# A Macaron block of two quantised FFNs around a selective scan: statistics by accumulator outputs, a shorter set-up for the FFN weight, and a later load of w_out

## The edit

For the second norm (`mid`) and the third (`post`) the sum of a row is taken as an accumulator output of the residual add on VectorE, GpSimd makes minus the mean, and ScalarE squares the centred row with an accumulator output; `bn_stats` and `bn_aggr` stay for the first norm alone. The FFN weight is rounded by writing it to 8-bit floats, a row at a time, as the activations are. `w_out` has a semaphore of its own and is loaded after the first two tiles of x, and VectorE does not wait for the transposed weight any more.

```diff
-X_LOAD, X_STATS, X_RSTD, X_QUANT, X_TRANS, X_EVAC, X_FFN, X_RES, X_RSTD2, X_NORM2, X_STORE, X_TRANS2, X_EVAC2 = (
-    AHEAD + i for i in (0, 2, 3, 4, 8, 9, 10, 13, 14, 15, 16, 16, 17))
+X_LOAD, X_STATS, X_RSTD, X_QUANT, X_TRANS, X_EVAC, X_FFN, X_RES, X_SQUARE, X_RSTD2, X_NORM2, X_STORE, X_TRANS2, X_EVAC2 = (
+    AHEAD + i for i in (0, 2, 3, 4, 8, 9, 10, 13, 14, 14, 15, 16, 16, 17))
-Y_LOAD, Y_OUT, Y_RES, Y_RSTD, Y_QUANT, Y_TRANS, Y_EVAC, Y_FFN, Y_LAST, Y_STORE = (
-    5, 3, 7, 8, 12, 16, 17, 17, 19, 20)
+Y_LOAD, Y_OUT, Y_RES, Y_SQUARE, Y_RSTD, Y_QUANT, Y_TRANS, Y_EVAC, Y_FFN, Y_LAST, Y_STORE = (
+    5, 3, 7, 9, 10, 12, 16, 17, 17, 19, 20)
 @block.sync
-                                 (w_x[:, :, :], w_x_d.rearrange("(c p) n -> p c n", p=P)),
-                                 (w_out[:, :, :], w_out_d.rearrange("(c p) n -> p c n", p=P))):
+                                 (w_x[:, :, :], w_x_d.rearrange("(c p) n -> p c n", p=P))):
...
+                if b == -2 and m == SLOTS - 6:
+                    sp.dma_start(w_out[:, :, :], w_out_d.rearrange("(c p) n -> p c n", p=P)).then_inc(w_out_loaded, 16)
 @block.gpsimd
+                j = tile_starting(m, X_RES, PRE_STEP)
+                if j is not None:
+                    t = nb * TILES + j
+                    pool.wait_ge(mid.dve, t * MID_DVE + RESIDUAL2)
+                    pool.tensor_scalar(mid.minus_mean[:, :], mid.total[:, :], -1.0 / DM, None, ALU.mult)\
+                        .then_inc(mid.pool, 1)
                 j = tile_starting(m, X_RSTD2, PRE_STEP)
...
+                    pool.wait_ge(mid.act, t * MID_ACT + SQUARED2)
+                    inverse_root(mid, MID_POOL, t, VAR_EPS2, 1.0 / DM, LN_EPS, mid.rstd)
...
+                j = tile_starting(m, Y_RES, POST_STEP)
...
+                    pool.tensor_scalar(post.mean, post.total[:, :], -1.0 / DM, None, ALU.mult).then_inc(post.mean_made, 1)
                 j = tile_starting(m, Y_RSTD, POST_STEP)
...
+                    pool.wait_ge(post.squared, t + 1)
 @block.scalar
+                j = tile_starting(m, X_SQUARE, PRE_STEP)
+                if j is not None:
+                    t = nb * TILES + j
+                    act.wait_ge(mid.pool, t * MID_POOL + MINUS_MEAN)
+                    wait(act, trans2, t)
+                    wait(act, conv_dve, nb * CH * CONV_STEPS)
+                    act.activation(mid.xn[:, :], mid.x[:, :], ACT.Square, bias=mid.minus_mean[:, :],
+                                   accum_out=mid.var).then_inc(mid.act, 1)
...
+                    j = tile_starting(m, Y_SQUARE, POST_STEP)
...
+                        act.activation(post.l[:, :], post.x[j % 2][:, :], ACT.Square, bias=post.mean,
+                                       accum_out=post.var).then_inc(post.squared, 1)
 @block.tensor
+                            pe.wait_ge(w_out_loaded, 16)
 @block.vector
-            chain(dve.tensor_scalar(scale, amax, 1.0 / FP6_MAX, Q_EPS, ALU.mult, ALU.max))
+            chain(dve.tensor_scalar(scale, amax, GRID_SCALE / FP6_MAX, GRID_SCALE * Q_EPS, ALU.mult, ALU.max))
             chain(dve.reciprocal(rscale, scale))
-            chain(dve.tensor_tensor(q4, w4, bc(rscale), ALU.mult))
...
-            chain(dve.tensor_tensor(q4, q4, bc(scale), ALU.mult))
+            for r in range(KM):
+                row = zs[0][:, r, :].rearrange("p (n q) -> p n q", q=QB)
+                rounded = per_block((pre, post)[r % 2].q8)
+                chain(dve.tensor_tensor(rounded, row, blocks_of_row(rscale, r), ALU.mult, saturate=False))
+                chain(dve.tensor_tensor(b_all[:, r, :].rearrange("p (n q) -> p n q", q=QB), rounded,
+                                        blocks_of_row(scale, r), ALU.mult))
-            dve.wait_ge(set_act, 2 + KM)
...
                 dve.scalar_tensor_tensor(out=out[:, :], in0=f.bank[:, :], scalar=0.5, in1=x[:, :], op0=ALU.mult,
-                                         op1=ALU.add).then_inc(done, 1)
+                                         op1=ALU.add, accum_out=total).then_inc(done, 1)
...
-                    dve.wait_ge(mid.dve, base + RESIDUAL2)
-                    yield from moments(mid, mid.x, base, STATS2)
...
-                    dve.tensor_tensor(x[:, :], post.bank[:, :], x[:, :], ALU.add).then_inc(post.dve, 1)
+                    dve.scalar_tensor_tensor(out=x[:, :], in0=post.bank[:, :], scalar=1.0, in1=x[:, :], op0=ALU.mult,
+                                             op1=ALU.add, accum_out=post.total[:, :]).then_inc(post.dve, 1)
                     yield
-                    dve.wait_ge(post.dve, base + 1)
-                    yield from moments(post, x, base + 1, STATS)
```

More of the change, by code:

```diff
@@ L35 @@
 LN_EPS, RMS_EPS, Q_EPS = 1e-5, 1e-6, 1e-30
-GRID_MAGIC = 1.5 * 2.0 ** 20
-EXPONENT = 0x7F800000
 GRID_SCALE = 64.0
@@ L69 @@
 PRE_DVE = RSCALE
-RESIDUAL2, STATS2, MOMENTS2 = range(1, 4)
-MID_DVE = MOMENTS2
-POST_DVE = 1 + RSCALE
+MID_DVE = RESIDUAL2 = 1
+POST_RESIDUAL, POST_ABSMAX, POST_RSCALE = range(1, 4)
+POST_DVE = POST_RSCALE
 VAR_EPS, RSTD, SHIFTED, BIASED, SCALE, ROUNDED, DEQUANT = range(1, 8)
 FFN_POOL = DEQUANT
-VAR_EPS2, RSTD2, VAR_RMS, RSTD_RMS, MINUS_MEAN, SHIFT, SHIFT_RMS, GAIN = range(1, 9)
+MINUS_MEAN, VAR_EPS2, RSTD2, VAR_RMS, RSTD_RMS, SHIFT, SHIFT_RMS, GAIN = range(1, 9)
 MID_POOL = GAIN
-NORMED2, RMSED = 1, 2
+SQUARED2, NORMED2, RMSED = 1, 2, 3
+MID_ACT = RMSED
 CONV_STEPS = 3
@@ L95, with __init__ @@
 class Ffn:
-    def __init__(self, sb, sem, name, own_q):
+    def __init__(self, sb, sem, name, own_q, two_pass):
         f32 = mybir.dt.float32
@@ L104, in __init__ @@
         self.qT = sb(f"{name}_qT", [P, KM, P], f32)
-        self.stats = sb(f"{name}_stats", [P, 6], f32)
-        self.mv = sb(f"{name}_mv", [P, 2], f32)
+        if two_pass:
+            self.total = sb(f"{name}_total", [P, 1], f32)
+            self.mean, self.mean_sign = sb(f"{name}_minus_mean", [P, 1], f32)[:, :], 1.0
+            self.var, self.var_scale = sb(f"{name}_squares", [P, 1], f32)[:, :], 1.0 / DM
+            self.mean_made = sem(f"{name}_mean_made")
+            self.squared = sem(f"{name}_squared")
+        else:
+            self.stats = sb(f"{name}_stats", [P, 6], f32)
+            self.mv = sb(f"{name}_mv", [P, 2], f32)
+            self.mean, self.mean_sign = self.mv[:, 0:1], -1.0
+            self.var, self.var_scale = self.mv[:, 1:2], 1.0
         self.ve = sb(f"{name}_ve", [P, 1], f32)
@@ L125, in __init__ @@
         self.x, self.xn = x, xn
-        self.stats = sb("mid_stats", [P, 6], f32)
-        self.mv = sb("mid_mv", [P, 2], f32)
+        self.total = sb("mid_total", [P, 1], f32)
+        self.var = sb("mid_squares", [P, 1], f32)[:, :]
         self.ve = sb("mid_ve", [P, 1], f32)
@@ L141, in build @@
           ffn_w_d, ffn_b_d, out_d):
-    f32, u32 = mybir.dt.float32, mybir.dt.uint32
+    f32 = mybir.dt.float32
     ALU, ACT, AX = mybir.AluOpType, mybir.ActivationFunctionType, mybir.AxisListType
@@ L194, in build @@
         tails = sb("tails", [P, B_SZ, CH, DCONV - 1])
-        pre, post = Ffn(sb, sem, "pre", own_q=True), Ffn(sb, sem, "post", own_q=False)
+        pre, post = Ffn(sb, sem, "pre", own_q=True, two_pass=False), Ffn(sb, sem, "post", own_q=False, two_pass=True)
         mid = SecondNorm(sb, sem, x=w_in[1][:, :, :].rearrange("p k c -> p (k c)"), xn=conv_in[:, DCONV - 1:])
@@ L210, in build @@
         ffn_w_loaded = sem("ffn_w_loaded")
+        w_out_loaded = sem("w_out_loaded")
         x_loaded = [sem(f"x_loaded{i}") for i in range(2)]
@@ L341, in pre_part @@
                     t = nb * TILES + j
-                    wait(sp, mid.act, t * 2 + NORMED2)
+                    wait(sp, mid.act, t * MID_ACT + NORMED2)
                     wait(sp, skip_loaded[j % 2], (nb - 2) * (TILES // 2) * 16)
@@ L349, in pre_part @@
                             wait(sp, mid.pool, (nb + 1) * TILES * MID_POOL)
-                            wait(sp, mid.act, (nb + 1) * TILES * 2)
+                            wait(sp, mid.act, (nb + 1) * TILES * MID_ACT)
                         wait(sp, in_proj, nb * 2 * CH + f - 1)
@@ L418, in _, with inverse_root @@
             pool.memset(reset[:, :], RESET).then_inc(pool_consts, 1)
-            pool.wait_ge(consts_loaded, 10 * 16)
+            pool.wait_ge(consts_loaded, 9 * 16)
             pool.tensor_scalar(half_bias[:, :], half_bias[:, :], 0.5, None, ALU.mult).then_inc(pool_consts, 1)
             pool.wait_ge(pool_consts, 4)
-            def inverse_root(f, steps, t, first, scale, eps, out, moments):
-                wait(pool, f.dve, moments)
+            def inverse_root(f, steps, t, first, scale, eps, out):
                 wait(pool, f.pool, t * steps + first - 1)
-                pool.tensor_scalar(f.ve[:, :], f.mv[:, 1:2], scale, eps, ALU.mult, ALU.add).then_inc(f.pool, 1)
+                pool.tensor_scalar(f.ve[:, :], f.var, scale, eps, ALU.mult, ALU.add).then_inc(f.pool, 1)
                 pool.wait_ge(f.pool, t * steps + first)
@@ L433, in shift @@
```

(89 more changed lines are left out.)

7 lines of the change are left out of this document (2 added, 5 removed).

## What the kernel has to compute

```python
x = x + 0.5 * ffn(layernorm(x))          # pre
x = x + mamba(layernorm(x))              # its first step is an rmsnorm
x = x + 0.5 * ffn(layernorm(x))          # post

def ffn(x):    return dequantised(quantise(x)) @ dequantised(quantise(weight)).T + bias
def mamba(x):
    x_proj, z = split(rmsnorm(x) @ W_in)                 # 1024 channels each
    xc = silu(causal_conv4(x_proj))
    dt, B, C = softplus(...), xc @ W_x                    # 16 states
    h = exp(dt * A) * h + dt * B * xc                     # scan over time
    y = (sum over states of h * C + xc * D) * silu(z)
    return y @ W_out + x
```

## Baseline

| what | before |
|---|---|
| time, median of 3 runs | 4723.4 us (4720.85 to 4727.31) |
| the profiled execution: its own time, its span | 4727.91 us, 4726.0 us |
| VectorE (DVE) busy | 4309.0 us, 91% |
| TensorE (PE) busy, mean granted clock | 4038.2 us, 85%, 0.938 |
| GpSimd (POOL) busy | 3535.3 us, 75% |
| ScalarE (ACT) busy | 2849.1 us, 60% |

### Its profile

One profiled execution on the slowest core, in us unless ns is written; L12 is line 12 of the kernel. 1 busy time (PEld: TensorE's weight loads), 2 busy tenths in 40 slices (PEclk: granted clock), 3 DMA queues, 4 the chain that ended last, 5 costly groups with the idle time before them and its releaser, 6 DMA issues. The chain is left out here.

```text
span 4726.0 us, 37812 instructions
## 1 busy us (share of the span) xinstructions
PE 4038.2 (85%) x9232; PEld 1711.5 (36%) x9232; DVE 4309.0 (91%) x3568; ACT 2849.1 (60%) x5589; POOL 3535.3 (75%) x3290
## 2 busy tenths in 40 slices
PE   3778897988979798897988979898997989979777
PEld 1233343434334343343434334343343434334332
DVE  3499999999999999999999999999999999999995
ACT  1466666666666656666666666666666566666652
POOL 2477868778786877868778786877868777786784
PEclk8889998999989999998999989899998989999899
DMA  2303012120211213012130211212012120211200
GB/s 58 116 21 105 23 38 94 38 102 28 71 62 39 96 34 105 23 38 94 38 105 25 74 59 41 94 36 103 23 38 94 42 102 27 94 38 38 79 18 14
DMA packets 126156, 279.95 MB, mean 59 GB/s; under 512 B 23392, under 2 KB 23392, under 8 KB 125936
## 3 DMA queue, kind: packets, MB, share of 16 engines
q1 hardware_dynamic: 125936, 277.54, 17.3%
HBM read 242.85 MB, written 34.64 MB: 59 GB/s over the span
## 5 line engine op out<-in xcount | busy, mean ns | idle before, releaser
L507 POOL TENSOR_TENSOR bx<-u,b_all 128x1024 f32<-128x1024 f32 x1024 | 2409.6, 2356 | 801.4 <-DVE hs L1090 774.7
L1090 DVE TENSOR_TENSOR_SCAN hs<-hs,bx 128x1024 f32<-128x1024 f32 x1024 | 2342.8, 2288 | 143.6 <-ACT hs L635 82.7
L809 PE MATMUL ys<-prod,ident 128*128 128x512 f32 x4096 | 1967.3, 621 | 286.3 <-DVE prod L1067 233.6
L635 ACT ACTIVATE hs<-dt,neg_a 128x512 f32<-128x512 f32 x2048 | 1331.7, 682 | 33.1
L809 PEld LDWEIGHTS ys<-prod,ident 128*128 128x128 f32 x4096 | 778.3, 196 | 1359.9 <-issue 911.0
L1067 DVE TENSOR_TENSOR prod<-hs,c_all 128x1024 f32<-128x1024 f32 x1024 | 1244.7, 1216 | 22.4 <-issue 7.3
L631 ACT ACTIVATE states<-hs 128x2 f32<-128x2 f32 x1022 | 173.7, 170 | 1157.0 <-DVE prod L1067 1152.9
L773 PE MATMUL xb<-xnT,w_in 128*128 128x512 f32 x1024 | 464.7, 597 | 3.9 <-ACT zs L703 2.1
L773 PE MATMUL pre_bank<-xnT,w_in 128*128 128x512 f32 x1024 | 464.5, 596 | 2.9 <-ACT zs L703 2.9
L773 PE MATMUL post_bank<-w_out,zs 128*128 128x512 f32 x1024 | 460.1, 592 | 3.9 <-DVE zs L1050 1.6
L773 PE MATMUL pre_bank<-ffn_wT,pre_qT 128*128 128x512 f32 x512 | 313.9, 769 | 143.2 <-ACT xnT L682 141.5
(11 more groups left out here) (120 smaller groups left out, 3603.5 us busy)
## 6 DMA issues: line engine op xcount, KB each, us to landing
w_in<-in_L_attn_W_in SPq DMA_DIRECT2D x256, 256.0 KB, 2.6
b_all<-params_d SPq DMA_DIRECT2D x128, 512.0 KB, 7.2
c_all<-params_d SPq DMA_DIRECT2D x128, 512.0 KB, 7.1
pre_x<-in_L_attn_x SPq DMA_DIRECT2D x64, 256.0 KB, 2.8
skip_d<-pre_l SPq DMA_DIRECT2D x64, 256.0 KB, 2.0
post_x<-skip_d SPq DMA_DIRECT2D x64, 256.0 KB, 2.7
out_dram<-post_x SPq DMA_DIRECT2D x64, 256.0 KB, 2.0
dt_raw<-params_d SPq DMA_DIRECT2D x16, 256.0 KB, 3.4
```

The lines of the kernel that those rows point to most:

```text
L507: pool.tensor_tensor(bx[:, (m + 1) % 2, :, :], u[:, k % 2, :].rearrange("p (o t) -> p o t", o=1).to_broadcast((P, 2, BT)), b_all[:, 2 * q: ...
L635: act.activation(hs[:, n % RING, h, :], dt[:, k % 2, :], ACT.Exp, scale=neg_a[:, k, 2 * q + h:2 * q + h + 1]).then_inc(decay_ready, 1)
L809: ins = pe.matmul(ys[:, :], ident[:, :], prod[:, pair % PRODS, h, :], start=i + h == 0, stop=i + h == PAIRS)
L1090: dve.tensor_tensor_scan(hs[:, m % RING, :, :].rearrange("p h t -> p (h t)"), hs[:, m % RING, :, :].rearrange("p h t -> p (h t)"), bx[:, m ...
```

## Measured

Change in run time: +1.5%.

The changed kernel takes 4793.6 us (median of 4 runs, 4791.6 to 4799.9) against 4722.1 us for the kernel before in the same session: a ratio of 1.0151, 95% interval 1.0135 to 1.0167. It is slower by some 71 us, where 94 us less were forecast.

What follows compares the result with a forecast made beforehand. The prediction took VectorE to bound the long middle; 82 us there plus 15 in the set-up minus 3 for opening and drain gave 94 us, 4723 to 4629; it predicted 4630 us, between 4598 and 4672.

Steps and rivals of the forecast that it cites:

- the set-up: Before the first tile's statistics: a new VectorE chain of some 9 us, ending near 16, gains 15 us of the possible 20.
- the sum for the long middle: Steady part: about 103 us of VectorE work goes, a fifth of the gain is lost, 82 us stay.
- VectorE is the limit: Long middle of the run: VectorE, busy 943 of 1000 us, bounds it; about 103 us of its work goes.
- A fifth of the gain to be lost to new waits: Steady part: the statistics' round trip through in-order queues that feed the scan costs a fifth; 82 us stay.
- Its idle third can hold: ScalarE: its idle third can take 128 added passes over 512 columns, roughly 90 us.
- The way to a slower kernel: Round trip delays the next scan by 2 us at each of 128 tiles: 256 us, about 4865 us; slower: 0.06.
- A few tenths: Opening and drain: the longer round trip adds a few tenths to each of four tiles in each, 3 us back.

## Review

### Why the prediction was wrong

The forecast was 94 us less: in the long middle 103 us off VectorE, of which a fifth would be lost to new waits and 82 stay, then 15 us in the set-up, less 3. Measured were 71 us more.

The main cause of the slowdown: GpSimd makes the input `bx` of every scan, takes its instructions in order, and now has to wait in the middle of its work for two hand-overs, the row sum from VectorE and the sum of squares from ScalarE. A kernel with all the added work, in which GpSimd took both sums from the tile before and so waited for neither, took 4697.6 us against 4793.6 us, and its stretch from the first scan to the last was 4460.5 us, as in the kernel before, not 4527.8. With the mean alone taken from the tile before, the stretch was 4498.6 us: 29 us of the 67 belong to the mean, 38 to the squares. With both sums from the tile before, the inverse roots can also start earlier than they did in the kernel before, so that time flatters the change a little.

What failed is the sum for the long middle: the worth of VectorE's time, the price of the new waits, and the added work on the other engines, which was put at nothing. Point by point (a slot is the time of one scan, 64 to a block, and scan n is the scan of slot n):

- "VectorE is the limit" in the steady part, because it is busy 943 of 1000 us, so that 103 us of its work are 103 us of time. This step failed first. With `bn_stats` and `bn_aggr` of both norms simply left out (111 us of instructions, 94 us of VectorE's busy time, since some overlap the next one) and nothing put in their place, the kernel took 4665.1 us against 4705.0 us with them: 40 us, not about 100, and part of the 40 goes with a higher TensorE clock (0.947 against 0.940 in the profiled runs). VectorE waits at fixed slots of every block: in the kernel before, averaged over 12 blocks, 1.24, 1.10 and 1.18 us for GpSimd's `bx` before scans 1, 8 and 15, 2.02 us for a block scale at slot 14, and 1.94, 1.19 and 1.94 us for ScalarE's decays before scans 31, 32 and 39. A slot made shorter just ahead of such a place turns into a longer wait there: without the statistics slot 12 fell by 0.72 us and slot 14 rose by 0.69. The prediction had these waits in its rows, 82.7 us on ScalarE and 59.7 us on GpSimd, and read them as proof that neither engine was far behind, where they marked the places at which VectorE was not the limit. The Trainium skill (Perfetto Trace Analysis, Identifying the Most-Contended Engine) says to take the engine with the highest occupancy first. That rule names the engine here, but not what its time is worth: the run without statistics gives 40 us for 111.
- "A fifth of the gain to be lost to new waits", some 21 us. This is the term with the largest error: the waits for the two sums cost 96 us (4793.6 us against 4697.6 us), more than the 40 us that there were to gain, so the sign turned. 82 us were to stay in the stretch of the scans, and it grew by 67.
- "Its idle third can hold" ScalarE's new passes, so that the added work costs nothing: this failed too. With the sums, the means and the Squares put in but not waited for, the kernel took 4697.6 us, 32 us more than without statistics (39 us in the profiled stretches). Most of that, 2.9 of 3.2 us a block, stands at slots 27 and 30, where VectorE waits for TensorE, and for ScalarE's decays that are themselves held up by TensorE's products: eight matmuls of the last FFN took 6.59 us a block there against 3.70 us without statistics, at a granted clock of 0.54 against 1.00 in the block looked at, which is nearly the lower of TensorE's two levels (1.2 and 2.4 GHz) against the upper. They came behind a wait of 3.22 us for ScalarE, against 2.53 us. With the second norm alone put back, both paces occur in one run: slot 30 took about 4.0 us in the blocks where these matmuls took 3.70 us, and 5.7 us or more in those where they took 5.40 us or more. Why the clock fell in some blocks and not in others is open.
- The way to a slower kernel was named in the prediction, a round trip in in-order queues that delays the next scan by 2 us at each of 128 tiles, and given 6%. The mechanism is what happened; only it does not strike every tile. It strikes where GpSimd's work already ran without a gap up to `bx`: slot 0 (+2.35 us a block), where GpSimd waits for the row sum, and slot 7 (+2.81 us), where the Square stood behind three Silu passes and two table loads of 1.28 us each, and GpSimd waited 2.32 us for it.
- The set-up: 15 us were forecast. With both norms put back and only the set-up, the load of w_out and the dropped wait changed, the kernel took 4705.0 us against 4726.8 us: 22 us, 14 to 28 by the interval. The first scan starts 20.4 us earlier. The chain on VectorE ended near 16 us, as forecast, and the constants did not hold it up; the term was, if anything, too small.
- "A few tenths" for each tile of the opening and the drain, 3 us in all. The opening lost 7 us of the set-up's 20 (first scan at 174.2 us with the norms put back, at 181.2 us with them changed), the drain 16.6 us. In the drain GpSimd waits for the mean of the next tile, behind its out-projection, before it rounds the tile at hand. With the third norm put back the drain is 70.9 us again, and with the mean alone taken from the tile before it is 73.9 us. TensorE's clock fell with the waits, from 0.95 to 0.86 in the drain; what it adds by itself was not measured.

By parts: the set-up is worth -22 us. On top of it the change of the second norm costs 66 us (4771.2 us with the third alone put back), and that of the third 9.5 us (4714.5 us with the second alone put back). Both together cost 13 us more than the sum of the two, which is no more than the runs of one such kernel lie apart.

### What to carry to other kernels

In a pipeline of in-order engines, a high busy share says which engine has most to do, not that time taken from it shortens the run. Find the slots in which it already waits, and for whom: savings ahead of such a slot are largely swallowed there, and a new hand-over to the engine that it waits for comes on top where that engine has no gap. Before work is moved off the busy engine, look at what the engine that must wait for the result does next, and at what its supplier does just before (a table load, say). A hand-over placed a slot or more behind the instruction that makes its value should avoid the wait; no run here tried this.

### What the runs showed of the hardware

An accumulator output is a second instruction. On VectorE it is an accumulator read of 82 to 83 ns, 128 of them 10.5 us, and in the profile the next instruction starts together with it; the prediction had put 8 us for this. The Trainium skill (VectorE: DVE Perf Modes, Two Vector instructions with no wait between them) says that an op that writes out its accumulator is two instructions. The trace agrees and gives the price. On ScalarE the read behind each Square takes 186 to 190 ns, beside 711 to 715 ns for the Square itself over 512 columns.
